# Bucket numbers packed four to a word, and eight one-hot blocks in the counting ring

**Trace summary.** The page is one execution under the profiler, slowest core; times in us unless marked ns, Lnnn a source line. Parts: engine busy times, 40 slices in busy tenths (PEclk is TensorE's granted clock), DMA queues, the critical chain, the costliest instruction groups (busy, mean ns, idle before and its releaser), DMA issues.

```text
span 5561.2 us, 96014 instructions
## 1 busy us (share of the span) xinstructions
PE 3591.6 (65%) x22609; PEld 2752.2 (49%) x22610; DVE 3060.8 (55%) x7001; ACT 965.7 (17%) x1878; POOL 2846.2 (51%) x2908
## 2 busy tenths in 40 slices
PE   0566679999799999999775520266665550166655
PEld 0455544555466666776555520255554550155554
DVE  4777730111377777777638970544445991544444
ACT  0233320010144444444212200000001210000001
POOL 2000024100277777777306777777761777777771
PEclk9777789999899999999876655566666665556666
DMA  2200011100122222222104562556661553566661
GB/s 55 26 0 0 0 30 52 30 1 1 67 70 68 67 69 69 69 71 67 30 27 98 107 176 59 149 164 193 192 182 41 108 110 91 154 165 193 193 184 55
DMA packets 562066, 484.60 MB, mean 87 GB/s; under 512 B 192481, under 2 KB 468841, under 8 KB 559260
## 3 DMA queue, kind: packets, MB, share of 16 engines
q0 software_dynamic: 86864, 172.48, 12.9%
q1 hardware_dynamic: 395884, 172.96, 11.8%
q10 hardware_dynamic: 79200, 137.73, 8.0%
HBM read 337.28 MB, written 145.62 MB: 87 GB/s over the span
## 4 chain that ended last, share of the span: by engine, by line
PE 33%; POOL 21%; issue 18%; DVE 14%; DVEq 5%; DMA 3%; ACT 2%; SPq 1%; ACTq 0%; POOLq 0%; PEldq 0%
POOL mem L586 19%; PE ps L822 9%; PE ps L780 6%; PE ps L812 5%; PE ps L706 2%; DVE rings L1576 2%; DVE mem L1703 2%; DVEq L1736 2%; PE ps L1004 1%; DVE rings L1504 1%; POOL gat L586 1%; DVE rings L1591 1%; PE ps L735 1%; PE ps L729 1%; PE ps L986 1%
## 5 line engine op out<-in xcount | busy, mean ns | idle before, releaser
L586 POOL DMA_INDIRECT mem<-tab,srcI x1616 | 1645.0, 1018 | 854.2 <-issue 486.5
L780 PE MATMUL ps<-rings 128*128 128x128 f32 x3328 | 772.0, 404 | 449.3 <-DVE rings L1591 381.2
L586 POOL DMA_INDIRECT rings<-tab,srcI x832 | 860.4, 1034 | 383.7 <-issue 239.5
L780 PEld LDWEIGHTS ps<-rings 128*128 128x128 f32 x3328 | 661.6, 295 | 559.7 <-issue 559.7
L1576 DVE TENSOR_TENSOR rings<-iota,dloc 128x512 f32<-128x512 f32 x624 | 429.4, 689 | 646.4 <-PE ps L780 627.3
L812 PE MATMUL ps<-rings,mem 128*128 128x128 bf16 x4160 | 366.9, 261 | 230.7 <-DVE rings L1504 182.4
L822 PE MATMUL ps<-mem 128*128 128x512 fp8e4 (+1 forms) x2450 | 485.3, 361 | 24.4 <-ACT mem L1199 15.5
L812 PEld LDWEIGHTS ps<-rings,mem 128*128 128x128 bf16 x4160 | 319.5, 120 | 278.2 <-DVE rings L1504 278.0
L608 POOL CAST mem<-mem 128x208 bf16<-128x208 f32 (+2 forms) x54 | 23.9, 443 | 760.5 <-issue 611.6
L986 PE MATMUL ps<-mem,rings 128*128 128x256 f32 x1664 | 408.0, 390 | 0.7 <-DVE mem L1718 0.7
L986 PEld LDWEIGHTS ps<-mem,rings 128*128 128x128 f32 x1664 | 330.0, 198 | 147.5 <-issue 111.6
(11 more groups left out here) (304 smaller groups left out, 5200.6 us busy)
## 6 DMA issues: line engine op xcount, KB each, us to landing
rows_d<-mem SPq DMA_DIRECT2D x404, 256.0 KB
rings<-rows_d ACTq DMA_DIRECT2D x376, 256.0 KB
mem<-tab,srcI POOLq DMA_INDIRECT x1616
mem<-ea_d SPq DMA_DIRECT2D x188, 90.0 KB
rings<-tab,srcI POOLq DMA_INDIRECT x832
rings<-rows_d ACTq DMA_DIRECT2D x160, 64.0 KB
run<-mem ACTq DMA_DIRECT2D x4, 1612.0 KB, 6.6
mem<-seg_d ACTq DMA_DIRECT2D x2, 3224.0 KB, 11.4
```

What stands on the lines that cost most here:

```text
L586: pool.indirect_dma_start(dst, None, table, bass.IndirectOffsetOnAxis(index, 0)).then_inc(S(sem), 16)
L780: return pe.matmul(ps[:, bass.ds(place, P)], hot[:, u * P:(u + 1) * P], rows[:, u * P:(u + 1) * P], start=False, stop=False, skip_group_ch ...
```

**Timings so far.**

| | us |
|---|---|
| median of three runs | 5575.39 |
| the profiled execution, its time | 5563.0 |
| its span | 5561.2 |
| TensorE busy (matmuls) | 3591.6 (65%) |
| VectorE busy | 3060.8 (55%) |
| GpSimd busy | 2846.2 (51%) |
| ScalarE busy | 965.7 (17%) |
| counting stage, first and last start of L1502 | 153.4 to 738.7 |
| in 153 to 453: TensorE / VectorE busy | 186.35 / 232.03 |
| granted TensorE clock there | 0.76 |

**Task.**

```python
edge_index = jnp.stack([src, dst])
x = _layernorm(x + _L0_gnn_ref(x, edge_index, ...))          # mean over neighbours, twice
x = _layernorm(x + _L1_gnn_ref(x, ..., edge_index))          # four GCN convolutions
x = _layernorm(x + _L2_gnn_ref(x, node_vec1, src, dst, ...)) # a message per edge, mean by destination
x = _layernorm(x + _L3_gnn_ref(x, edge_weight, ..., edge_index))  # two attention layers
```

```python
edge_feat = jnp.concatenate([m00, m11, m01.reshape(-1, 3 * MUL), m10.reshape(-1, 3 * MUL)], axis=1)
sums = jax.ops.segment_sum(edge_feat, edge_dst, num_segments=n)
```

**Modification.** The ring gets eight blocks. The bucket numbers, plus one, of each group of four are packed into one word, five bits each, by five small VectorE operations in the setup. TensorE in the counting stage, and VectorE for groups of more than one bucket in the message stage, load that word once and take the four numbers out with shifts and masks in registers.

```diff
-CRING = 4
+CRING = 8
...
+        quad_word = gat[0:1, 4 * BUCKETS + ITEMS_RUN // GROUP:4 * BUCKETS + 2 * (ITEMS_RUN // GROUP)].bitcast(I32)
...
+        def quad_buckets(eng, k):
+
+            word = eng.value_load(quad_word[0:1, bass.ds(k, 1)], min_val=0, max_val=(1 << 5 * GROUP) - 1)
+            return [((word >> 5 * (GROUP - 1 - j)) & 31).with_bounds(min_val=1, max_val=BUCKETS) for j in range(GROUP)]
...
                     for u in range(RING):
                         c = u % CRING
-                        if c == 0:
-                            _, buckets = nc.values_load_multi_w_load_instructions(
-                                bk_row[0:1, bass.ds(i * RING + u, CRING)], engines=(mybir.EngineType.PE,), min_val=0,
-                                max_val=BUCKETS - 1)
-
-                        pe.wait_ge(S("count_zeroed"), buckets[c] + 1)
+                        if u % GROUP == 0:
+                            buckets_from_1 = quad_buckets(pe, i * QUADS + u // GROUP)
+
+                        pe.wait_ge(S("count_zeroed"), buckets_from_1[u % GROUP])
                         pe.wait_ge(S("count_ready"), i * RING + (u + 1))
...
+            dve.wait_ge(S("item_in"), 32)
+            numbers = cut(rows[0:1, 8 * IBLK:8 * IBLK + ITEMS_RUN], GROUP)
+            word = hot[0:1, 0:ITEMS_RUN // GROUP]
+            link(vec.tensor_scalar(rows[0:1, 8 * IBLK:8 * IBLK + ITEMS_RUN], bk_row[:], 1.0, None, ALU.add))
+            link(vec.scalar_tensor_tensor(word, numbers[:, :, 0], 32.0, numbers[:, :, 1], ALU.mult, ALU.add))
+            link(vec.scalar_tensor_tensor(word, word, 32.0, numbers[:, :, 2], ALU.mult, ALU.add))
+            link(vec.scalar_tensor_tensor(word, word, 32.0, numbers[:, :, 3], ALU.mult, ALU.add))
+            link(vec.tensor_copy(quad_word, word))
             dve.wait_ge(S("item_rows"), 16 * 2 * IBLK)
...
-            def add_tile(k, g, j):
-                b = dve.value_load(bk_row[0:1, bass.ds(k * GROUP + j, 1)], min_val=0, max_val=BUCKETS - 1)
-                dst, o = sums[:, bass.ds(b * 256, 256)], sums_at(g, j)
+            def add_tile(k, g, j, bucket_from_1):
+                dst, o = sums_from_1[:, bass.ds(bucket_from_1 * 256, 256)], sums_at(g, j)
...
                 with dve.Else():
+                    buckets_from_1 = quad_buckets(dve, k)
                     for j in range(GROUP):
-                        add_tile(k, g, j)
+                        add_tile(k, g, j, buckets_from_1[j])
...
                 with dve.Else():
-                    messages(i, k, g, between=lambda j: add_tile(k - 2, g, j))
+                    buckets_from_1 = quad_buckets(dve, k - 2)
+                    messages(i, k, g, between=lambda j: add_tile(k - 2, g, j, buckets_from_1[j]))
```

**After the run.** Run time went down by 2.2%.

The kernel takes 5444.72 us (median of four runs, 5440.51 to 5448.81) against 5571.3 us for the kernel before in the same comparison. The ratio is 0.9778, 95% interval 0.9767 to 0.979: 126.6 us less. The profiled execution of after has a span of 5445.1 us, that of before 5561.2 us: 116.1 us less.

A forecast was written before the change was run, and what follows sets the result against it. TensorE was taken to bound the counting stage: 208 x (1.76 + 0.3) + 40 = 468 us, taken as 487 us with some coupling left. Saving 100 us there and 5 us in the message stage gave 5470 us, between 5420 and 5540.

The forecast's parts named there:

- Faster, by nearly all in the counting stage: Whole kernel: 100 us saved where edges are counted, nearly all on the path to the end; faster by over 0.2%: 0.91.
- Four register loads open every group: Counting stage, TensorE: four register loads start each group while VectorE runs out of blocks; the change leaves one load.
- With only four blocks each engine stops whenever the other does: Counting stage: the short ring makes TensorE and VectorE hold each other up; VectorE loses 127.4 us waiting for blocks.
- TensorE's time a group as the array's busy 1.76 us and 0.3 us for load and unpacking: Counting stage after the change: 208 groups at 1.76 + 0.3 us, plus 40 us waiting for ScalarE, make 468 us.
- TensorE just above VectorE after the change, 468 against 441 us: Counting stage: TensorE needs 468 us, slightly more than VectorE's 441 us for 832 tiles.
- some coupling left: Counting stage: TensorE and VectorE still hold each other up somewhat, so 487 us is taken instead of 468 us.
- 5 us in the message stage: Message stage: three loads fewer in some 20 mixed groups, at most 27 us, much hidden by TensorE, save 5 us.
- The five new setup operations for nothing: Setup: five single-partition operations run while VectorE waits for item rows and add about nothing.
- TensorE stays in its slow bursts and unpacking is dearer than loading, the way to a slower kernel: Counting stage: 2.31 us bursts, unpacking 0.1 us a group dearer; 21 us lost, about 5596 us; slower by over 0.2%: 0.04.

**Why the direction was right, and which steps missed.**

The main cause is this. In the counting stage TensorE's instruction stream set the pace, by testing each of four loaded bucket numbers against its bounds: 0.28 us a test, about 1.1 us in each of 208 groups. The packed word needs one test. Leaving the tests out, with the same load of four registers and eight blocks, moved the kernel from 5568.91 to 5416.89 us; eight blocks alone moved it from 5569.28 to 5568.91 us, the packed word alone to 5462.94 us.

**Faster, by nearly all in the counting stage: right.** The stage took 122.4 us less, where the medians differ by 126.6 us and the two profiled executions by 116.1 us. I had foreseen 100 us there and 5470 us for the kernel; it took 5444.72 us.

**"Four register loads open every group": wrong.** The trace has 208 loads before and 208 after, one a group; a load of four registers took 332 ns, a load of one 301 ns. The four tests behind the load were the cost, and the prediction had no term for them.

**"With only four blocks each engine stops whenever the other does": wrong as a cause.** With eight blocks and the old load nothing moved, ratio 0.9999. TensorE's period was 2.48 us in a group and VectorE's 2.1 us; a ring between two engines smooths their stops, but doesn't make the slower one faster. Only with the word, which alone brought the period down to about 2.0 us, was the ring worth 18 us.

**TensorE's time a group as the array's busy 1.76 us and 0.3 us for load and unpacking: mis-sized in both terms, and near in the sum by luck.** With 40 us of waiting at the bucket changes they gave 468 us for the stage, which took 463.6 us. But the array's busy time fell to 1.53 us a group (317.8 us over 208), as the granted clock in the stage rose from 0.77 to 0.90, and from load to first matmul pass 0.93 us, of which some 0.55 us and not 0.3 us show as idle time between two bursts. The one error made up for the other. Nor do the two terms simply add up: in the kernel before, bursts of 1.29 and 2.31 us started at one period, so a longer burst only left less idle time behind it, and the stream set the pace.

The sum that fits the rows goes by the stream. A group has three tests fewer, 3 x 0.28 = 0.84 us, and three register operations more (seven shifts and masks for four additions, whose rows start about 0.10 us apart), some 0.3 us. The difference is 0.55 us, and the period of most groups fell by just that, from 2.48 to 1.93 us; in 208 groups it is 114 us. The other 8 us of the stage's 122.4 us are not accounted for. They don't come from the bucket changes: the idle time put down to ScalarE falls from 40.0 to 30.0 us, but both traces have a gap of about 1.66 us at the same 24 places, and after the change six of the 24 stand under VectorE's name.

**TensorE just above VectorE after the change, 468 against 441 us: the order held.** VectorE's floor shows in the kernel without tests, 431.9 us, in which it idles 0.4 us; after the change it still idles 24.5 us and the stage takes 463.6 us. The allowance of 19 us for "some coupling left", on top of TensorE's 468, is most of what made the forecast of 487 us too long.

**5 us in the message stage: not there.** In groups of more than one bucket VectorE's loads fell from 80 to 20, yet the stage spans 1197.1 us against 1196.7 us. The prediction took three loads fewer for up to 27 us less on VectorE, of which TensorE would hide most. VectorE's own saving was small instead: 18.0 us of idle time ahead of the additions went, but the idle time ahead of the first operation of the groups' messages rose from 77.4 to 92.0 us, 14.6 us more, since in each of the 20 groups the one load, its test and its shifts now stand there. VectorE's wait for TensorE hardly changed (136.6 us before, 135.6 us after).

**The five new setup operations for nothing: right.** They take 0.4 to 0.7 us each where VectorE waits for DMA; the first tile of the counting stage starts at 152.8 us, against 153.4 us before.

**TensorE stays in its slow bursts and unpacking is dearer than loading, the way to a slower kernel: it didn't happen.** The granted clock in the stage rose from 0.77 to 0.90. Unpacking wasn't free, seven shifts and masks about 0.10 us apart in a group, but the three tests that went cost more, 0.28 us each.

**What to carry to other kernels.**

When an engine's bursts start at a fixed period whatever their length, look at its instruction stream: register loads, bounds tests and register arithmetic are not in its busy time, and the idle column puts their time down to whichever semaphore came last. Count the tests, not the loads: load several small numbers as one word, test once, take them apart in registers, or, where the numbers are in bounds by construction, leave the test out and mask them, which was the faster of the two here (5416.89 against 5444.72 us). Make a ring deeper only after the slower side has been made fast enough for the other to catch up with.

**What the runs showed of the hardware.**

- A load of four registers from SBUF on TensorE's stream takes 332 ns, of one register 301 ns: about 10 ns for each further one. The Trainium skill, "Runtime: NRT & Kernel Launch", section "Instruction fetch mechanics", gives about 200 ns a register for loads from HBM, even in bulk. An estimate by that page is 0.6 us more for four registers than for one; these loads from SBUF don't follow it.
- A bounds test of a loaded value shows as 146 and 18 ns in its rows and takes 0.28 us of TensorE's stream; a shift, mask or addition in registers shows as 32 to 36 ns and takes about 0.10 us.
- In the kernel before, 20 matmuls of one shape took 2.31 us in one burst and 1.29 us in the next (starts 426.15 and 429.02 us). The stage's mean granted clock was 0.77 where TensorE idled 230.7 of 586.8 us, and 0.90 where it idled 157.6 of 463.8 us. The Trainium skill, "TensorE: Matmul & The Clock Gate", Part 1, has the clock at 1.2 or 2.4 GHz by how busy the engine has been; the traces agree in direction.
- VectorE's 128x640 comparison took 385 ns (median) where it was held up often and 368 ns where it never waited. Nothing tried here says why.
